# Graph attention in batches of steps: where in a batch the next batch's chain of the maximum begins

## The chip, the cores and the metric

One core of a Trainium2 chip runs the whole kernel as one program. The metric is the device time in microseconds (us), as the median over runs. The engines are PE (TensorE), DVE (VectorE), ACT (ScalarE), POOL (GpSimd) and SP (SyncE); each runs its own instruction stream in order and waits on semaphores for the others.

## What is computed

A layer norm, a graph attention layer with two batch norms and a feed-forward network, another layer norm, and a mixture of six experts, top two, over 3125 nodes of 256 features. The part that matters here is the attention over 50000 edges, sorted by destination:

```
s = sum over channels of Q*K / sqrt(32)                  # per node and head (8 heads)
alpha = leaky_relu(s[src] + s[dst], 0.2)                 # per edge, self loops too
m = segment_max(alpha, dst)
e = exp(alpha - m[dst])
attn[dst] += V[src] * e          # and the sum of e per dst, by which it is divided
```

## The kernel before, in words

**Stages.** The program plans the steps (which edges belong to which window of 128 destination nodes), projects Q, K and V and writes a table of node rows to memory, runs the steps (`run_steps`, the subject here, from about 119 to 676 us), and then merges the attention, does the feed-forward network, the routing and the experts.

**Steps and batches.** A step is up to 128 edges of one window of nodes. 16 steps make a batch, and there are 26 batches (`SB`, `BATCHES`). For every step POOL gathers 128 rows of the node table, by source node, with one indirect transfer (line 600). The rows of a batch lie in one of three buffers (`RING`); from the fourth batch on, a gather waits for the sums (`home_done`) of the batch three before, four steps at a time.

**The sums.** For every step PE multiplies a one-hot matrix (edge to node of the window, made by ACT) with the rows, which ACT and DVE have scaled by the exponents: `sum_steps`, line 970, two matmuls of 272 columns into one of three banks. DVE then adds the bank to the window's home rows (`add_home`, line 756). So a sum waits for the add of three sums earlier, and an add for its sum and for the add before it. The messages (`messages`, line 835), rows times exponents, are made in groups of four steps.

**The chain of the maximum.** The exponents of a batch need the running maximum per destination and head over all edges, and that passes through the engines many times. While batch b is summed, the chain of batch x = b + 1 goes on, in this order:

1. ACT copies the scores of x out of the gathered rows (`copy_scores`, line 655; it waits until all 16 gathers of x have landed); PE transposes them (`transpose_scores`, line 920); ACT copies them back (`copy_scores_T`, 659).
2. DVE runs two scans for maxima within the steps (`local_maxima`, 762 to 764); PE moves the steps' ends together (`step_ends`, 944); DVE joins the steps (`join_steps`, 779 to 784); PE spreads the result (`step_outer`, 948, 949).
3. DVE runs the two scans again with it (`run_maxima`, 790 to 795); PE transposes back (`transpose_back`, 953).
4. DVE adds source and destination scores (`edge_scores`, 807 to 810; the latter are looked up by PE in `look_up`, 936, and reduced by `dst_scores`, 799), applies the leaky slope (`leaky_scores`, 815 to 819) and subtracts the maximum (`exponents`, 826, 827); ACT takes the exponents (`exponent`, 669 to 672); DVE makes the change of the maximum (`changes`, 842) and the first messages of x; PE spreads the change (`spread_change`, 958).

Batch x then begins on DVE with `rescale` (852, 853) and its first sum.

**One-hots.** ACT makes the one-hots of the batch after next (`make_hot`, 644 and 647: four instructions and one, per group of four steps), PE transposes those of x (`transpose_hot`, 927), ACT copies them (`copy_hot`, 665), and ACT also makes the float32 copy of those of b that the sums use, group by group in two buffers (`home_hot`, 679): group g waits until the sums of group g - 2 are done.

**Order.** There is no scheduler: the order on ACT, DVE and PE within a batch is written out by hand in the three functions called `batch`. A wait holds up all that stands behind it on its engine.

Of the kernel before, what the change touches and what calls it, by code (L numbers as in the profile page):

```python
# [46 lines left out]
RING = 3  # L47
# [436 lines left out]
def run_steps(nc, a, io, keep, plan, home, wts, vself):  # L484
# [92 lines left out]
    def more(b, n):  # L577

        return not isinstance(b, int) or b + n < BATCHES
# [56 lines left out]
    @block.scalar  # L636
    def _(act):
        def make_hot(x, k, g):

            if past(x, RING):  # L640
                act.wait_ge(hotT_done, x * NG - RING * NG + g + 1)
            apart(act, act_passed)
            for s in range(G):
                last = nc.scalar.activation(away[:, g % 2, s, :], plan["iota"][:], ACT.Abs, bias=plan["negRel"][:, bass.ds(x * SB + g * G + s, 1)])  # L644
            last.then_inc(away_ready, 1)
            act.wait_ge(away_ready, x * NG + g + 1)
            nc.scalar.activation(hot16[:, k, g, :, :], away[:, g % 2, :, :], ACT.Relu, bias=1.0, scale=-1.0).then_inc(hot_ready, 1)  # L647

        def copy_scores(x, k, r):

            for g in range(NG):
                act.wait_ge(gathered[k][g], r * (16 * G) + 16 * G)
            if past(x):
                act.wait_ge(arg_ready, x)
            nc.scalar.copy(ss[:], rows[k][:, :, D:ROW]).then_inc(ss_ready, 1)  # L655

        def copy_scores_T(x):
            act.wait_ge(ssT_done, x + 1)
            nc.scalar.copy(ssT[:], psS).then_inc(ssT_ready, 1)

        def copy_hot(x, g):
            act.wait_ge(hotT_done, x * NG + g + 1)
            if past(x) or g >= 2:
                act.wait_ge(sd_done, x * NG + g - 1)
            nc.scalar.copy(hotT[:, g % 2, :, :], psHot[g % 2][:]).then_inc(hotT_ready, 1)  # L665

        def exponent(x, k):
            act.wait_ge(was_ready, x + 1)
            nc.scalar.activation(ratio[:], wasr[:], ACT.Exp).then_inc(ratio_ready, 1)
            act.wait_ge(arg_ready, x + 1)  # L670
            nc.scalar.activation(psExp[:], ar[:], ACT.Exp).then_inc(exp_ready, 1)  # L671
            nc.scalar.activation(rows[k][:, :, D:ROW], ar[:], ACT.Exp).then_inc(exp_ready, 1)

        def home_hot(b, k, g):

            if past(b) or g >= 2:
                act.wait_ge(home_done, b * SB + g * G - G)
            act.wait_ge(hot_ready, b * NG + g + 1)
            nc.scalar.copy(hotHome[:, g % 2, :, :], hot16[:, k, g, :, :]).then_inc(home_hot_ready, 1)  # L679

        def batch(b, k, r):
            x, kx = b + 1, (k + 1) % RING
            home_hot(b, k, 1)
            if more(b, 1):
                copy_scores(x, kx, r + (k + 1) // RING)
                copy_hot(x, 0)
                copy_hot(x, 1)
                copy_scores_T(x)
            home_hot(b, k, 2)
            if more(b, 2):  # L690
                make_hot(b + 2, (k + 2) % RING, 0)
                make_hot(b + 2, (k + 2) % RING, 1)
            if more(b, 1):
                copy_hot(x, 2)
                copy_hot(x, 3)
            home_hot(b, k, 3)
            if more(b, 2):
                make_hot(b + 2, (k + 2) % RING, 2)
            if more(b, 1):
                home_hot(x, kx, 0)  # L700
                exponent(x, kx)
            if more(b, 2):
                make_hot(b + 2, (k + 2) % RING, 3)
        run_edges(act)
        for g in range(NG):
            make_hot(0, 0, g)
        for g in range(NG):
            copy_hot(0, g)
        copy_scores(0, 0, 0)
        copy_scores_T(0)  # L710
        make_hot(1, 1, 0)
        make_hot(1, 1, 1)
        exponent(0, 0)
        home_hot(0, 0, 0)
        make_hot(1, 1, 2)
        make_hot(1, 1, 3)
        in_rounds(act, batch)

    LINKS = 15

    @block.vector
    def _(dve):
# [132 lines left out]
        def batch(b, k, r):  # L855

            x, kx = b + 1, (k + 1) % RING
            w0 = windows(mybir.EngineType.DVE, b, 0)
            rescale(b, w0[0])
            add_home(b, k, 0, w0[0])  # L860
            messages(b, k, 1)
            add_home(b, k, 1, w0[1])
            add_home(b, k, 2, w0[2])
            if more(b, 1):
                local_maxima(x)
            w1 = windows(mybir.EngineType.DVE, b, 1)
            add_home(b, k, 3, w0[3])
            messages(b, k, 2)
            add_home(b, k, 4, w1[0])
            if more(b, 1):  # L870
                join_steps(x, kx)
            add_home(b, k, 5, w1[1])
            add_home(b, k, 6, w1[2])
            if more(b, 1):
                run_maxima(x)
            w2 = windows(mybir.EngineType.DVE, b, 2)
            add_home(b, k, 7, w1[3])
            messages(b, k, 3)
            add_home(b, k, 8, w2[0])
            if more(b, 1):  # L880
                dst_scores(x)
            add_home(b, k, 9, w2[1])
            if more(b, 1):
                edge_scores(x)
            add_home(b, k, 10, w2[2])
            if more(b, 1):
                leaky_scores(x, kx)
            w3 = windows(mybir.EngineType.DVE, b, 3)
            add_home(b, k, 11, w2[3])
            if more(b, 1):  # L890
                exponents(x)
            add_home(b, k, 12, w3[0])
            if more(b, 1):
                changes(x)
            add_home(b, k, 13, w3[1])
            if more(b, 1):
                messages(x, kx, 0)
            add_home(b, k, 14, w3[2])
            add_home(b, k, 15, w3[3])

        local_maxima(0)
# [12 lines left out]
    def _(pe):  # L914
# [36 lines left out]
        def transpose_back(x):  # L951
            pe.wait_ge(runT_ready, x + 1)
            nc.tensor.transpose(psS, runT[:], ident[:]).then_inc(run_done, 1)
# [19 lines left out]
        def batch(b, k, r):  # L973
# [5 lines left out]
            sum_steps(b, k, 0, 2)  # L979
            transpose_hot(x, kx, 0)  # L980
            transpose_hot(x, kx, 1)
            transpose_scores(x)
            w0, w1 = (windows(mybir.EngineType.PE, x, g) for g in (0, 1))
            sum_steps(b, k, 2, 4)
            look_up(x, 0, w0)
            sum_steps(b, k, 4, 6)
            step_ends(x)
            look_up(x, 1, w1)
            w2, w3 = (windows(mybir.EngineType.PE, x, g) for g in (2, 3))
            sum_steps(b, k, 6, 8)  # L990
            step_outer(x)
            transpose_hot(x, kx, 2)
            transpose_hot(x, kx, 3)
            sum_steps(b, k, 8, 9)
            look_up(x, 2, w2)
            look_up(x, 3, w3)
            sum_steps(b, k, 9, 10)
            transpose_back(x)
            sum_steps(b, k, 10, 12)
            sum_steps(b, k, 12, 16)  # L1000
            spread_change(x)

# [910 lines left out]
```

## Time and profile before

| | |
|---|---|
| median of 3 runs | 1130.13 us (1129.2 to 1131.16) |
| the profiled execution | 1130.74 us, its span 1129.0 us |
| mean granted clock of PE | 0.875 of full speed |
| busy, share of the span | PE 73%, DVE 63%, POOL 49%, ACT 44% |
| gathers of the steps on POOL (line 600) | 416, 396.8 us |
| sums on PE (line 970) | 832 matmuls, 308.0 us |
| adds on DVE (line 756) | 416, 180.0 us |
| messages on DVE (line 835) | 104, 126.3 us |

The profile is of one execution. The span runs from its first instruction to its last; the shares of busy time are means over all stages, and the steps fill a little less than half of the span. In a timeline an entry may stand for several like instructions (x4), and the bracket behind it tells how long its engine was idle ahead of it and what ended that. PEld is the loading of weights on PE, which overlaps its matmuls.

### The profile page before, as it was taken

Reading aid. Unit: us, or ns where it says so; the run is one execution under the profiler, and the core shown is the slowest. Engines: PE = TensorE matmul, PEld = TensorE weight load, DVE = VectorE, ACT = ScalarE, POOL = GpSimd, SP = SyncE. Lnnn points to the kernel's source line nnn. Section 1 sums busy time; section 2 is a strip of 40 time slices with the busy share of each in tenths; the row PEclk is TensorE's granted clock in tenths of the full one; section 3 lists DMA queues with packets and bytes.
Section 4 is the critical chain, followed back from the end, with each engine's and each line's share of the span. In section 5 each row is a group of like instructions: output and inputs, shape, how many; then the busy total and the mean of one; then the engine's idle time right before and its main releaser. Section 6 shows DMA issues by size and latency. Waiting matters only on the chain. (4 is left out here: it accounts for less than half of the span.)

```text
span 1129.0 us, 14790 instructions
## 1 busy us (share of the span) xinstructions
PE 828.1 (73%) x3636; PEld 530.9 (47%) x3636; DVE 706.4 (63%) x1899; ACT 494.7 (44%) x1198; POOL 558.7 (49%) x591
## 2 busy tenths in 40 slices
PE   4699357776777878767777675799967159999950
PEld 2366234443444444444444433344454148888840
DVE  7666448787787887878878788822265932222226
ACT  0233666565665656656566511121143024444410
POOL 2011677777777777777777504000000037777730
PEclk9899559899988898998889896999978569999985
DMA  5011754344333344344343300260011012322338
GB/s 170 14 48 48 189 178 108 109 108 110 107 108 109 108 109 108 107 110 110 107 110 109 87 0 1 88 222 0 1 50 67 0 47 94 94 94 94 94 120 267
DMA packets 66873, 107.36 MB, mean 95 GB/s; under 512 B 16473, under 2 KB 49262, under 8 KB 66798
## 3 DMA queue, kind: packets, MB, share of 16 engines
q0 software_dynamic: 25728, 71.99, 22.7%
q1 hardware_dynamic: 41070, 34.50, 9.6%
q8 instruction: 31, 0.51, 0.2%
q14 instruction: 44, 0.36, 0.1%
HBM read 88.73 MB, written 17.72 MB: 94 GB/s over the span
## 5 line engine op out<-in xcount | busy, mean ns | idle before, releaser
L600 POOL DMA_INDIRECT steps_rows<-node_table,plan_step_srcI x416 | 396.8, 954 | 135.5 <-issue 114.2
L970 PE MATMUL steps_psHome<-steps_rows,steps_hotHome 128*128 128x272 f32 x832 | 308.0, 481 | 64.4 <-DVE edges_home L756 33.9
L756 DVE TENSOR_TENSOR edges_home<-edges_home,steps_psHome 128x272 f32 x416 | 180.0, 433 | 96.9 <-PE steps_psHome L970 71.4
L970 PEld LDWEIGHTS steps_psHome<-steps_rows,steps_hotHome 128*128 128x128 f32 x832 | 151.7, 216 | 151.1 <-DVE edges_home L756 85.5
L644 ACT ACTIVATE steps_away<-plan_iota,plan_negRel 128x128 bf16<-128x128 f32 x416 | 132.0, 389 | 0.0
L835 DVE TENSOR_TENSOR steps_rows<-steps_rows,steps_psExp 128x1024 f32<-128x1024 f32 x104 | 126.3, 1214 | 0.3 <-ACT steps_psExp L671 0.3
L1705 POOL DMA_INDIRECT experts_xg<-x_rows,dense_gatherI x60 | 67.8, 1129 | 109.4 <-POOLq L1884 91.5
L679 ACT CAST steps_hotHome<-steps_hot 128x512 f32<-128x512 bf16 x104 | 64.2, 617 | 66.2 <-PE steps_psHome L970 66.2
L1712 POOL DMA_INDIRECT expert_rows<-experts_zo,dense_scatterI x60 | 59.6, 993 | 36.4 <-DVE experts_zo L1766 26.4
L251 PE MATMUL project_psQKV<-nodes_wqkv,project_xnT_ring 128*128 128x512 f32 (+1 forms) x200 | 69.9, 493 | 0.0
L647 ACT ACTIVATE steps_hot<-steps_away 128x512 bf16<-128x512 bf16 x104 | 65.5, 630 | 3.3
L1766 DVE TENSOR_TENSOR experts_zo<-experts_psE,dense_eb 128x256 f32<-128x256 f32 x60 | 25.5, 425 | 66.0 <-PE experts_psE L1822 66.0
L665 ACT COPY steps_hotT<-steps_psHot 128x512 bf16<-128x512 bf16 x104 | 55.7, 586 | 18.5 <-PE steps_psHot L927 18.5
L1758 DVE COPY experts_wbuf<-dense_ew 128x1028 f32 x30 | 20.8, 697 | 68.5 <-ACT experts_h L1739 67.7
L1739 ACT ACTIVATE experts_h<-experts_psB,experts_wbuf 128x256 f32<-128x256 f32 x60 | 28.4, 473 | 70.8 <-PE experts_psB L1811 70.8
L1811 PE MATMUL experts_psA<-experts_xgT,experts_wbuf 128*128 128x256 f32 x240 | 58.6, 388 | 0.8 <-ACT experts_xgT L1730 0.8
L1822 PE MATMUL experts_psE<-dense_ew,experts_h 128*128 x240 | 56.9, 380 | 0.7 <-ACT experts_h L1739 0.7
L1811 PE MATMUL experts_psB<-experts_h,experts_wbuf 128*128 128x256 f32 x240 | 57.2, 382 | 0.0
L920 PE MATMUL steps_psJoin<-all_ident,steps_ss 128*128 128x128 f32 x26 | 9.2, 353 | 64.8 <-ACT steps_ss L655 64.8
L165 POOL COPY all_xnT<-project_xnT_ring 128x256 f32 (+1 forms) x25 | 10.0, 400 | 90.8 <-ACT project_xnT_ring L185 90.8
L1811 PEld LDWEIGHTS experts_psA<-experts_xgT,experts_wbuf 128*128 128x128 f32 x240 | 46.6, 195 | 7.7 <-issue 1.1
L1251 PE MATMUL ffn_psF<-all_xnT,all_w 128*128 (+2 forms) x112 | 45.7, 562 | 5.5 <-DVE all_xnT L1279 5.5
(301 smaller groups left out, 1267.8 us busy)
## 6 DMA issues: line engine op xcount, KB each, us to landing
steps_rows<-node_table,plan_step_srcI POOLq DMA_INDIRECT x416, 2.8
experts_z<-expert_rows SPq DMA_DIRECT2D x12, 512.0 KB, 8.8
node_table<-project_qkv SPq DMA_DIRECT2D x25, 132.0 KB, 1.7
edges_x_rows<-node_table SPq DMA_DIRECT2D x1, 3200.0 KB
edges_x_rows<-in_x_dram SPq DMA_DIRECT2D x1, 3072.0 KB
dense_xN<-in_x_dram SPq DMA_DIRECT2D x1, 3072.0 KB
dense_ew<-in_L_ffn_expert_w_dram SPq DMA_DIRECT2D x4, 768.0 KB
x_rows<-route_x SPq DMA_DIRECT2D x6, 512.0 KB, 2.9
```

The lines of the kernel that those rows point to most:

```text
L251: last = nc.tensor.matmul(psQKV[k][:, lo:hi], xnT_ring[:, k, c * P:(c + 1) * P], wqkv[:, c, lo:hi], start=(c == 0), stop=(c == DC - 1))
L600: pool.indirect_dma_start(rows[b % RING][:, s, 0:ROW], None, io["table"], bass.IndirectOffsetOnAxis(plan["srcI"][:, b * SB + s:b * SB + s ...
L644: last = nc.scalar.activation(away[:, g % 2, s, :], plan["iota"][:], ACT.Abs, bias=plan["negRel"][:, bass.ds(x * SB + g * G + s, 1)])
L647: nc.scalar.activation(hot16[:, k, g, :, :], away[:, g % 2, :, :], ACT.Relu, bias=1.0, scale=-1.0).then_inc(hot_ready, 1)
L679: nc.scalar.copy(hotHome[:, g % 2, :, :], hot16[:, k, g, :, :]).then_inc(home_hot_ready, 1)
L756: nc.vector.tensor_tensor(h, h, psHome[(k * SB + s) % BANKS][:, 0:HOME], ALU.add).then_inc(home_added, 1)
L835: nc.vector.tensor_tensor(v, v, ex, ALU.mult).then_inc(msg_ready, 1)
L970: nc.tensor.matmul(psHome[(k * SB + s) % BANKS][:, 0:HOME], hotHome[:, s // G % 2, s % G, :], rows[k][:, s, :], start=True, stop=True).the ...
L1705: pool.indirect_dma_start(xg[:, i % GRING, b, :], None, io["x2"], bass.IndirectOffsetOnAxis(gatherI[:, col:col + 1], 0)).then_inc(gathered ...
L1712: pool.indirect_dma_start(io["mixed"], bass.IndirectOffsetOnAxis(scatterI[:, col:col + 1], 0), zo[:, i % 2, b, :], None).then_inc(zo_out[i ...
L1811: last = nc.tensor.matmul(ps[o][:, 0:S], wbuf[:, i % 2, lo:lo + P], src[:, i % 2, c, :], start=(c == 0), stop=(c == DC - 1))
L1822: last = nc.tensor.matmul(psE[b][:, 0:D], h2[:, i % 2, c, b * P:(b + 1) * P], ew3[:, bass.ds(e, 1), c, :].rearrange("p a n -> p (a n)"), s ...
```

## The change

In batch b, with x = b + 1:

- On ACT, `copy_scores` and `copy_scores_T` of x go from behind the second home group to behind the fourth, ahead of `copy_hot` 2 and 3. `copy_hot` 2 and 3 go behind the fourth home group as well. The two groups of one-hots made behind the third home group stay where they are, and so stand ahead of the copy of the scores.
- On PE, `transpose_scores` goes from behind sum 1 to behind sum 7, `step_ends` from behind sum 5 to behind sum 8, `step_outer` from behind sum 7 to behind sum 9, `transpose_back` from behind sum 9 to behind sum 11.
- On DVE, `local_maxima` goes from behind add 2 to behind add 7, `join_steps` from behind add 4 to behind add 8, `run_maxima` from behind add 6 to behind add 10 (and behind `dst_scores`, which goes from behind add 8 to behind add 9), `edge_scores` from behind add 9 and `leaky_scores` from behind add 10 to behind add 12, `exponents` from behind add 11 to behind add 13, `changes` and the first messages of x from behind adds 12 and 13 to behind add 14.

No instruction is added or taken away.

```diff
--- before.py
+++ after.py
@@ -682,18 +682,18 @@
             x, kx = b + 1, (k + 1) % RING
             home_hot(b, k, 1)
             if more(b, 1):
-                copy_scores(x, kx, r + (k + 1) // RING)
                 copy_hot(x, 0)
                 copy_hot(x, 1)
-                copy_scores_T(x)
             home_hot(b, k, 2)
             if more(b, 2):
                 make_hot(b + 2, (k + 2) % RING, 0)
                 make_hot(b + 2, (k + 2) % RING, 1)
+            home_hot(b, k, 3)
             if more(b, 1):
+                copy_scores(x, kx, r + (k + 1) // RING)
+                copy_scores_T(x)
                 copy_hot(x, 2)
                 copy_hot(x, 3)
-            home_hot(b, k, 3)
             if more(b, 2):
                 make_hot(b + 2, (k + 2) % RING, 2)
             if more(b, 1):
@@ -861,41 +861,39 @@
             messages(b, k, 1)
             add_home(b, k, 1, w0[1])
             add_home(b, k, 2, w0[2])
-            if more(b, 1):
-                local_maxima(x)
             w1 = windows(mybir.EngineType.DVE, b, 1)
             add_home(b, k, 3, w0[3])
             messages(b, k, 2)
             add_home(b, k, 4, w1[0])
-            if more(b, 1):
-                join_steps(x, kx)
             add_home(b, k, 5, w1[1])
             add_home(b, k, 6, w1[2])
-            if more(b, 1):
-                run_maxima(x)
             w2 = windows(mybir.EngineType.DVE, b, 2)
             add_home(b, k, 7, w1[3])
+            if more(b, 1):
+                local_maxima(x)
             messages(b, k, 3)
             add_home(b, k, 8, w2[0])
             if more(b, 1):
-                dst_scores(x)
+                join_steps(x, kx)
             add_home(b, k, 9, w2[1])
             if more(b, 1):
-                edge_scores(x)
+                dst_scores(x)
             add_home(b, k, 10, w2[2])
             if more(b, 1):
-                leaky_scores(x, kx)
+                run_maxima(x)
             w3 = windows(mybir.EngineType.DVE, b, 3)
             add_home(b, k, 11, w2[3])
+            add_home(b, k, 12, w3[0])
+            if more(b, 1):
+                edge_scores(x)
+                leaky_scores(x, kx)
+            add_home(b, k, 13, w3[1])
             if more(b, 1):
                 exponents(x)
-            add_home(b, k, 12, w3[0])
+            add_home(b, k, 14, w3[2])
             if more(b, 1):
                 changes(x)
-            add_home(b, k, 13, w3[1])
-            if more(b, 1):
                 messages(x, kx, 0)
-            add_home(b, k, 14, w3[2])
             add_home(b, k, 15, w3[3])
 
         local_maxima(0)
@@ -979,24 +977,24 @@
             sum_steps(b, k, 0, 2)
             transpose_hot(x, kx, 0)
             transpose_hot(x, kx, 1)
-            transpose_scores(x)
             w0, w1 = (windows(mybir.EngineType.PE, x, g) for g in (0, 1))
             sum_steps(b, k, 2, 4)
             look_up(x, 0, w0)
             sum_steps(b, k, 4, 6)
-            step_ends(x)
             look_up(x, 1, w1)
             w2, w3 = (windows(mybir.EngineType.PE, x, g) for g in (2, 3))
             sum_steps(b, k, 6, 8)
-            step_outer(x)
+            transpose_scores(x)
             transpose_hot(x, kx, 2)
             transpose_hot(x, kx, 3)
             sum_steps(b, k, 8, 9)
+            step_ends(x)
             look_up(x, 2, w2)
             look_up(x, 3, w3)
             sum_steps(b, k, 9, 10)
+            step_outer(x)
+            sum_steps(b, k, 10, 12)
             transpose_back(x)
-            sum_steps(b, k, 10, 12)
             sum_steps(b, k, 12, 16)
             spread_change(x)
```

## Rows read from the trace of the kernel before

**Rows 1.** The gathers' own line: count, duration in ns min/median/max, first and last start.

```profile
L600 POOL DMA_INDIRECT steps_rows<-node_table,plan_step_srcI x416: 942/946/1302, 118.8 to 641.0; - x139
```

**Rows 2.** Waits from 160 to 676 us: waiting, waited for, total us, times, longest.

```profile
ACT steps_ss L655 <- DMA steps_rows<-node_table,plan_step_srcI: 80.7, 25, 4.9
...
PE steps_psJoin L920 <- ACT steps_ss L655: 64.8, 25, 4.3
```

**Rows 3.** Timeline of the last batches: start us, us, engine, line, operation, idle before.

```profile
645.14 0.30 ACT L655 COPY steps_ss<-steps_rows 128x128 f32<-128x128 f32 x1 [4.90 <-DMA steps_rows<-node_table,plan_step_srcI]
...
661.67 1.68 PE L970 MATMUL steps_psHome<-steps_rows,steps_hotHome 128*128 128x272 f32 x6 [0.79 <-issue]
...
669.58 0.44 DVE L756 TENSOR_TENSOR edges_home<-edges_home,steps_psHome 128x272 f32 x1 [0.21 <-PE steps_psHome L970]
...
675.61 0.44 DVE L756 TENSOR_TENSOR edges_home<-edges_home,steps_psHome 128x272 f32 x1 [0.21 <-DVE edges_home L756]
```

**Rows 4.** Timeline, one batch near 400 us, columns as before.

```profile
401.04 0.44 DVE L756 TENSOR_TENSOR edges_home<-edges_home,steps_psHome 128x272 f32 x1
401.39 1.21 DVE L835 TENSOR_TENSOR steps_rows<-steps_rows,steps_psExp 128x1024 f32<-128x1024 f32 x1
...
402.52 0.43 DVE L756 TENSOR_TENSOR edges_home<-edges_home,steps_psHome 128x272 f32 x1
...
402.94 0.33 PE L920 MATMUL steps_psJoin<-all_ident,steps_ss 128*128 128x128 f32 x1 [2.01 <-ACT steps_ss L655]
...
403.71 2.10 PE L970 MATMUL steps_psHome<-steps_rows,steps_hotHome 128*128 128x272 f32 x4 [0.44 <-issue]
...
406.37 1.27 ACT L644 ACTIVATE steps_away<-plan_iota,plan_negRel 128x128 bf16<-128x128 f32 x4
...
408.21 1.26 ACT L644 ACTIVATE steps_away<-plan_iota,plan_negRel 128x128 bf16<-128x128 f32 x4
...
411.44 0.63 ACT L679 CAST steps_hotHome<-steps_hot 128x512 f32<-128x512 bf16 x1
411.96 1.28 ACT L644 ACTIVATE steps_away<-plan_iota,plan_negRel 128x128 bf16<-128x128 f32 x4
...
419.14 1.16 PE L970 MATMUL steps_psHome<-steps_rows,steps_hotHome 128*128 128x272 f32 x4 [0.79 <-issue]
...
420.13 0.61 PE L927 MATMUL steps_psHot<-steps_ident,steps_hot 128*128 128x128 bf16 x8
```

**Rows 5.** Timeline, the chain of batch 0 with no sums beside it.

```profile
144.52 0.30 ACT L655 COPY steps_ss<-steps_rows 128x128 f32<-128x128 f32 x1 [0.16 <-DMA steps_rows<-node_table,plan_step_srcI]
...
146.73 0.25 DVE L764 TENSOR_TENSOR steps_ends<-plan_of_step,steps_local 128x32 f32<-128x32 f32 x1
...
147.34 0.14 DVE L779 COPY steps_ahead<-steps_ahead 8x1 f32<-8x1 f32 x1 [0.36 <-PE steps_psJoin L944]
...
148.97 0.19 DVE L790 TENSOR_TENSOR steps_picked<-steps_psJoin,plan_of_step 128x32 f32<-128x32 f32 x1 [0.38 <-PE steps_psJoin L949]
...
150.99 0.29 DVE L809 TENSOR_TENSOR steps_am<-steps_psJoin,steps_sd 128x128 f32<-128x128 f32 x1 [0.39 <-PE steps_psJoin L953]
...
151.88 0.27 DVE L819 TENSOR_TENSOR steps_rows<-steps_psJoin,plan_isLast 128x128 f32<-128x128 f32 x1
...
152.89 1.22 DVE L835 TENSOR_TENSOR steps_rows<-steps_rows,steps_psExp 128x1024 f32<-128x1024 f32 x1 [0.35 <-ACT steps_psExp L671]
...
154.75 2.18 PE L970 MATMUL steps_psHome<-steps_rows,steps_hotHome 128*128 128x272 f32 x4
...
156.73 1.06 PE L927 MATMUL steps_psHot<-steps_ident,steps_hot 128*128 128x128 bf16 x8
```

**Rows 6.** Busy time by stretch (PE, PEld, DVE, ACT, POOL), granted clock, DMA.

```profile
403.70:407.50 3.80, 3.79 (x12) 2.55 (x12) 2.00 (x6) 1.98 (x7) 2.89 (x4) 0.55 0.41 108
```

**Rows 7.** Timeline of PE alone, another batch.

```profile
503.77 0.33 PE L920 MATMUL steps_psJoin<-all_ident,steps_ss 128*128 128x128 f32 x1 [1.51 <-ACT steps_ss L655]
504.54 1.16 PE L970 MATMUL steps_psHome<-steps_rows,steps_hotHome 128*128 128x272 f32 x4 [0.43 <-DVE edges_home L756]
```

## The prediction

> **What bounds the kernel now.** I read the page first, then the gathers' line, the waits, and the timeline of one batch, of the first and of the last. The gathers on POOL start 416 times between 118.8 and 641.0 us [rows 1], which is (641.0 - 118.8) / 415 = 1.258 us from start to start, 0.946 of it the instruction and 0.30 the pause behind each; 16 of them make a batch, 20.13 us. There is no hole in this series, so POOL sets the pace of the loop. The other engines follow it: 25 times ACT stands at the copy of the scores until the rows have landed, 80.7 us in all, and PE stands behind ACT at the transpose of the scores for 64.8 us in all, 2.6 a batch [rows 2]. That wait falls between the second and the third sum of the batch before. Behind the last gather (start 641.0 [rows 1], its rows used from 645.14) come 14 sums of batch 24 with the chain of batch 25 among them, up to the first sum of batch 25 at 661.67, and then 16 sums up to the end of the last add at 675.61 + 0.44 = 676.05 [rows 3]. This tail of 30.9 us is the only part of the loop that gathers don't pace. What comes behind it is the same code before and after, and moves with it.
>
> **The change, first part: the wait moves.** No instruction is added or removed. On ACT the copy of the scores goes behind the copy of the fourth group of one-hots, on PE the transpose of the scores goes behind sum 7, on DVE the chain begins behind add 7. No gather and no SP transfer is moved. A gather waits for the sums of three batches earlier; those sums come sooner in relation to it, so POOL gets no new wait. What is now queued behind the waiting copy on ACT: the two late copies of one-hots, one group of one-hots, the next home group and the exponents; behind the waiting transpose on PE: all of the sums from 8 on, and so DVE's adds. If POOL still paces, the batch stands eight sums in when the rows land, not two, and the tail is shorter.
>
> **Second part: the chain with less beside it.** I walk from the copy of the scores (time 0) to the first sum of the next batch. Batch 0 shows the chain with no sums beside it [rows 5], the steady batch shows what is put between [rows 4].
> - Copy to the last step of the local maxima: 146.73 - 144.52 = 2.21, and 0.2 for that step.
> - Messages of group 3 and add 8: 402.52 - 401.39 = 1.13 and 401.39 - 401.04 = 0.35, so the join starts at 3.9. The step ends need 147.34 - 146.73 = 0.61 and hide behind the messages.
> - Join to the run maxima alone: 148.97 - 147.34 = 1.63. Add 10 now stands ahead of the run maxima, and its sum 10 stands behind the outer product on PE: about 0.7 for a sum (an estimate, from two in 1.16 [rows 4]) and 0.35 for the add, less 0.3 that overlaps: 0.75. Run maxima at 6.3. Add 9 and the sum over the destination scores lie in the hole.
> - Run maxima to the maximum per edge alone: 150.99 - 148.97 = 2.02. Add 12 stands ahead of it and sum 12 behind the transpose back: 1.0 more. 9.3.
> - To the last leaky step 151.88 - 150.99 = 0.89; to the messages alone 152.89 - 151.88 = 1.01, with 0.3 for add 13 (add 14 hides in ACT's exponents): 11.5. The messages' own 1.21 and 0.1 to the first sum: 12.8.
> - PE ran at half clock there (two sums in 2.18 [rows 5], against 1.16 [rows 4]); at full clock its three transposes and small products save about 0.2: **12.6 us**. Bounds: 154.75 - 144.52 = 10.2 if all that is put between were hidden, 13.9 if nothing were (seven adds and a message more, 7 x 0.35 + 1.13).
> Before, the same way took 661.67 - 645.14 = 16.5 [rows 3], so this half of the loop gains 3.9 us.
>
> **Third part: what is late next.** From the first sum to the next copy of the scores ACT now has a series of its own. It waits for sums 0 to 3: two sums and the eight transposes of one-hots, 420.13 + 0.61 - 419.14 = 1.60, and two sums of 1.16 [rows 4]. Then the third home group 0.52 (411.96 - 411.44), two groups of one-hots at 408.21 - 406.37 = 1.84 each, the fourth home group 0.52, and only then the copy: 1.60 + 1.16 + 0.52 + 3.68 + 0.52 = **7.5 us**. Before, these one-hots were made behind the copy and lay beside the chain. DVE's own way, to add 7, is little shorter: the last batch reaches it 669.58 - 661.67 = 7.9 behind its first sum [rows 3], less 0.65 because add 15 now goes ahead of it.
> So one turn takes 12.6 + 7.5 = 20.1 us without any wait for gathers, against 20.13 from the gathers. The 2.6 us of room per batch are used up, and whatever else is late counts 23 times.
>
> **The clock.** The granted clock was 0.55 from 403.70 to 407.50, near its lower level of 1.2 GHz [rows 6], behind a wait of PE of 2.01 us, and two sums took 2.10 there against 1.16 [rows 4]; behind a wait of 1.51 it did not fall, and two sums took 1.16 [rows 7]. Changed, PE has no single wait of 2 us, but it is thinly used twice: from the end of sum 15 to the first sum of the next batch (some 3 us with only the small product of the change in it), and ahead of the transpose of the scores (some 1.3 us). If the clock falls at the first place, the stretch of sums 0 to 3 is hit: from 3.04 + 2.10 (batch 0, half clock: 156.73 + 1.06 - 154.75 [rows 5]) to 1.60 + 1.16, so 2.4 us at most and 0 at least; one slow stretch of 3.8 us covers about half, some 1.2. If it falls at the other, the transposes, sum 8 and the look-ups are slower, some 0.8. I take a fall in four turns of ten, 0.4 us, between one in each turn ([rows 4, 6] show what nearly every batch shows now) and none (as in rows 7). A turn of **20.5 us**. The Trainium skill (TensorE: Matmul & The Clock Gate, section "A second HAM failure mode: psum-queue depth-cycling") tells of a kernel whose clock swings because the engine idles briefly and often between groups of matmuls; no run here shows it yet, and it is the second rival.
>
> **The sum.** The first copy in the loop: 154.75 + 3.04 + 2.10 + 4.72 (ACT's series) = 164.6. 23 turns T lead to the copy for batch 24. Batch 24 makes no one-hots, so its turn is 12.6 + 7.1 = 19.7 (sum 7 sets it, a little ahead of its add at 7.9 - 0.65). Then 12.6 for the last chain and 676.05 - 661.67 - 0.65 = 13.7 for the last batch. End = 210.6 + 23 T. With T = 20.5: 682.1, 6.0 us behind 676.05. Even is T = 20.24. The profiled execution took 1130.74 (span 1129.0), the median of the runs 1130.13, 0.6 less; 6.0 on the median gives **1136 us**.
>
> **Rivals.**
> 1. *POOL still paces.* If the clock stays up, T is 20.1, the copy meets the landing, and only the tail changes: 645.14 + 12.6 + 13.7 = 671.5, 4.6 us earlier: 1125.5. It decides at T = 20.13. For it: the walk at full clock gives just that, and the clock held after 1.51 us. Against it: it needs every piece of the walk hidden as assumed, with no room. The Trainium skill (Perfetto Trace Analysis, section "What 'DMA-bound' means") says a kernel can be bound by the sequencer that issues its DMAs, whose track is then solid; the gathers before are so, and by that rule the loop can't get longer while that track stays solid: this rival.
> 2. *The clock swings each turn,* at both places: T = 21.2 to 21.4, the end at 698 to 703, 22 to 27 us later: 1152 to 1157. For it: some 3 us of PE with next to nothing. Against it: sums 0 to 3 and 12 to 15 are dense.
> 3. *It cancels.* T between 20.14 and 20.34, within 2.3 us of before: 1128 to 1132.
>
> **Numbers.** Forecast (T 20.34 to 20.9) 0.37, rival 1 0.29, rival 3 0.14, rival 2 0.20. Range: from 1125, the tail's gain with nothing against it, to 1155, where most of rival 2 is in. A measurement of this kernel tells about 0.2%, 2.3 us, from no change: faster 0.29, same 0.14, slower 0.57. Faster and slower both have weight; the likeliest case alone spans 1132 to 1146.
>
> **What would show it.** The starts of the copy of the scores (line 655 before) 20.5 apart, not 20.1, with little idle for gathers ahead of them; the way from copy to first sum near 12.6; one-hots (line 644) right ahead of the fourth home group and the copy; gathers with their last start still near 641; the end of the last add near 682. Copies 20.13 apart with a wait for the gathers left would be rival 1, and sums 0 to 3 at half clock in each batch rival 2. Wrong would be the walk if the chain took over 13.5 at full clock, or if ACT's series were not what the copy waits for.

## The result and the profile after

The changed kernel takes 1172.62 us (median, 1168.78 to 1173.87), the kernel before on the same chip 1130.39 (1129.2 to 1131.16): a ratio of 1.037, interval 1.035 to 1.039, 42.2 us slower. The sign was forecast; the size was not: 1172.62 lies 17.6 us above the upper end of the range. The profiled execution took 1172.69 us (span 1170.9).

The gathers of the changed kernel (the line that answers to [rows 1]; under it, idle time of POOL ahead of them, us and times, and what ended it):

```profile
L600 POOL DMA_INDIRECT steps_rows<-node_table,plan_step_srcI x416: 940/946/1133, 118.6 to 663.9; - x139
...
  PE steps_psHome L968: 35.6, 38
```

The series that paced the loop now has holes. From start to start it takes (663.9 - 118.6) / 415 = 1.314 us where it took 1.258, and POOL stands 35.6 us for sums of PE. The same line of the kernel before has 12.2:

```profile
  PE steps_psHome L970: 12.2, 40
```

The waits of the changed kernel from 160 to 676 us (waiting, waited for, total us, times, longest), to be read beside [rows 2]:

```profile
ACT steps_ratio L669 <- DVE steps_was_arg L826: 97.4, 23, 4.3
...
DVE edges_home L756 <- PE steps_psHome L968: 74.8, 123, 1.3
...
PE steps_psJoin L918 <- ACT steps_ss L655: 37.5, 24, 2.2
...
PE steps_psJoin L951 <- DVE steps_runT L795: 25.1, 23, 1.1
```

The first row of [rows 2] has no successor: the copy of the scores never waits for gathers any more. PE still waits for that copy, 1.6 us a batch instead of 2.6. ACT waits 4.2 us a batch for the arguments of the exponents, which is the chain on DVE, and DVE waits for PE's sums 123 times. The kernel before had this last row too:

```profile
DVE edges_home L756 <- PE steps_psHome L970: 70.8, 45, 5.5
```

The total is nearly the same, but 45 waits of 1.6 us have become 123 of 0.6: five adds in each batch now stand and wait for their sum, and the steps of the chain stand behind some of them.

Busy time by stretch in the changed kernel, columns as in [rows 6] (stretch, length, PE, PEld, DVE, ACT, POOL, granted clock, DMA share, GB/s). The first row is the loop from the copy of the scores for batch 1 to that for batch 24, the next two are single turns, then come three pieces of the first of them and, for each of the two, the stretch from 8 to 4 us ahead of the next copy, in which sums 0 to 3 of the next batch lie (in the second turn sums 0 and 1 began 1.1 us before it, at 440.93):

```profile
163.49:668.89 505.40, 388.33 (x1702) 252.31 (x1702) 378.95 (x1035) 293.01 (x760) 361.58 (x381) 0.74 0.38 103
...
405.81:426.91 21.10, 15.38 (x74) 10.04 (x74) 16.49 (x46) 12.73 (x34) 15.19 (x16) 0.84 0.39 104
426.91:450.02 23.11, 18.80 (x74) 12.19 (x74) 16.91 (x46) 12.78 (x35) 15.89 (x17) 0.63 0.36 98
...
405.80:410.60 4.80, 3.42 (x27) 2.28 (x27) 4.03 (x13) 3.40 (x10) 3.66 (x4) 0.98 0.41 106
410.60:417.70 7.10, 6.01 (x16) 3.88 (x15) 4.64 (x18) 0.62 (x1) 4.75 (x6) 0.53 0.36 96
417.70:426.91 9.21, 5.94 (x35) 3.88 (x34) 7.84 (x18) 8.73 (x23) 6.78 (x8) 1.00 0.40 109
...
418.91:422.91 4.00, 2.91 (x21) 2.38 (x22) 3.47 (x8) 3.64 (x9) 3.04 (x4) 1.00 0.41 113
...
442.02:446.02 4.00, 4.00 (x22) 2.94 (x21) 2.41 (x5) 1.90 (x5) 2.36 (x3) 0.68 0.39 108
```

The same loop of the kernel before:

```profile
160.92:623.63 462.71, 347.84 (x1702) 206.07 (x1702) 369.91 (x1035) 291.78 (x759) 350.60 (x369) 0.90 0.40 109
```

A turn was 462.71 / 23 = 20.12 us and is 505.40 / 23 = 21.97. The instructions are as many as before (1702 on PE, 1035 on DVE), but PE is busy with them for 40 us more, at a clock of 0.74 instead of 0.90. The three pieces tell where the clock is lost. In the first turn it is up at the transpose of the scores and until the outer product (0.98). It is 0.53 in the chain from there to the end of sum 15, and 1.00 behind that. That stretch of the chain, 4.8 to 11.9 us behind each copy, is at 0.50 to 0.55 in all 24 turns. The second place is sums 0 to 3: 1.00 in 13 turns, as at 418.91, and 0.57 to 0.68 in ten, as at 442.02. The 13 turns take 20.7 to 21.4 us, 274.96 in all or 21.15 each; the ten take 22.8 to 23.2, 230.44 in all or 23.04 each. (274.96 + 230.44 = 505.40.) In 16 of the 23 turns the fall in the chain begins sooner than in the first: there the stretch from 2.5 to 4.8 us behind the copy, with the look-ups, sum 9 and the outer product, is at 0.50 too. Of the 13 turns, the seven with this early fall take 21.31 us each, the other six 20.97.

This is the timeline of the first turn (start us, us, engine, line, operation, idle before), with the last copy and the last add of the loop under it:

```profile
405.81 0.29 ACT L655 COPY steps_ss<-steps_rows 128x128 f32<-128x128 f32 x1
406.16 0.33 PE L918 MATMUL steps_psJoin<-all_ident,steps_ss 128*128 128x128 f32 x1 [1.13 <-ACT steps_ss L655]
...
410.18 0.43 PE L946 MATMUL steps_psJoin<-steps_join_max,plan_to_head 8*128 8x32 f32 x2 [0.45 <-DVE steps_join_max L784]
410.66 2.18 PE L968 MATMUL steps_psHome<-steps_rows,steps_hotHome 128*128 128x272 f32 x4
...
412.08 0.44 DVE L756 TENSOR_TENSOR edges_home<-edges_home,steps_psHome 128x272 f32 x1 [1.10 <-PE steps_psHome L968]
...
412.43 0.18 DVE L790 TENSOR_TENSOR steps_picked<-steps_psJoin,plan_of_step 128x32 f32<-128x32 f32 x1
...
413.93 0.48 PE L951 MATMUL steps_psJoin<-all_ident,steps_runT 128*128 128x128 f32 x1 [1.09 <-DVE steps_runT L795]
...
415.53 0.44 DVE L756 TENSOR_TENSOR edges_home<-edges_home,steps_psHome 128x272 f32 x1 [0.77 <-PE steps_psHome L968]
...
415.89 0.28 DVE L807 TENSOR_TENSOR steps_at<-steps_ss,steps_sd 128x128 f32<-128x128 f32 x1
...
419.60 1.16 PE L968 MATMUL steps_psHome<-steps_rows,steps_hotHome 128*128 128x272 f32 x4 [0.80 <-issue]
...
426.91 0.29 ACT L655 COPY steps_ss<-steps_rows 128x128 f32<-128x128 f32 x1
...
690.40 0.29 ACT L655 COPY steps_ss<-steps_rows 128x128 f32<-128x128 f32 x1
...
717.91 0.44 DVE L756 TENSOR_TENSOR edges_home<-edges_home,steps_psHome 128x272 f32 x1 [0.21 <-DVE edges_home L756]
```

The outer product is done at about 410.7 and the run maxima could begin (their first step is the row of L790). But add 10 stands ahead of them on DVE and waits for sum 10, which PE issues behind the outer product and which takes 1.09 us at the low clock: the run maxima begin at 412.43. Then the other way round: PE stands for 1.09 us until the chain gives it the transpose back, and the steps on the edges (L807) stand behind add 12, which waits for sum 12 behind that transpose. So this part of the loop stretches with PE's clock.

### The profile page after: what moved, and what is told of

It reads as the page before. It is cut to its first block and busy times, and to the rows that moved or that the text cites. A ratio compares the mean times of both kernels' runs of the same rounds, so it can differ in the third digit from the quotient of the medians.

```text
span 1170.9 us, 14790 instructions
## 1 busy us (share of the span) xinstructions
PE 872.4 (75%) x3636; PEld 580.8 (50%) x3636; DVE 716.6 (61%) x1899; ACT 496.0 (42%) x1198; POOL 557.8 (48%) x591
## 5 line engine op out<-in xcount | busy, mean ns | idle before, releaser
L968 PE MATMUL steps_psHome<-steps_rows,steps_hotHome 128*128 128x272 f32 x832 | 345.1, 550 | 37.7 <-issue 27.0
L968 PEld LDWEIGHTS steps_psHome<-steps_rows,steps_hotHome 128*128 128x128 f32 x832 | 191.8, 259 | 92.6 <-issue 37.1
L669 ACT ACTIVATE steps_ratio<-steps_was_arg 1x8 f32<-1x8 f32 x26 | 5.4, 208 | 107.4 <-DVE steps_was_arg L826 107.4
```

Of the source, the lines that this page charges most:

```text
L968: nc.tensor.matmul(psHome[(k * SB + s) % BANKS][:, 0:HOME], hotHome[:, s // G % 2, s % G, :], rows[k][:, s, :], start=True, stop=True).the ...
```

## The experiments

Two theories to begin with. *Clock*: the steps at full clock fit into 20 us as walked, and the clock is all of the loss. *Series on ACT*: the one-hots that now stand ahead of the copy are what is too long. Later a third: *order on DVE*, by which the low clock costs as much as it does because chain steps stand behind adds that wait for sums. Edits are to the changed kernel unless another is named; turns are a loop's length from the 1st to the 24th copy of the scores, by 23.

### e1_filled: small transposes in PE's waits

The fillers are more work on PE, into a tile that no output reads. They are 40 a batch (10, 4, 10, 10 and 6), not the 34 that the expectation counts.

```diff
+        def warm(n):
+            for _ in range(n):
+                nc.tensor.transpose(psHot[1][:, 0, :], ident16[:], ident16[:])
...
             sum_steps(b, k, 6, 8)
+            warm(10)
             transpose_scores(x)
...
+            warm(4)
             step_outer(x)
             sum_steps(b, k, 10, 12)
+            warm(10)
             transpose_back(x)
             sum_steps(b, k, 12, 16)
+            warm(10)
             spread_change(x)
+            warm(6)
```

> The changed kernel, with 34 transposes of a constant added on PE per batch, into a bank that nobody reads then: 10 ahead of the transpose of the scores, 4 ahead of the outer product, 10 ahead of the transpose back, 10 ahead of the product of the change, 6 behind it. They lie where PE waits. Theory (the clock falls in every turn, and that is what the turn is longer by): the granted clock in the steps goes from about 0.72 to near 1, a turn from 21.97 to 20.1 to 20.4 us, the whole from 1172 to between 1126 and 1136. Rival (the chain is as long by itself, through the trips between the engines, and the clock is only a sign of PE's waits): the turn stays near 21.5 to 22 and the whole at 1165 us or more, or longer, since the fillers stand ahead of the chain's own products.

1136.32 us against 1129.63, ratio 1.006 (1.004 to 1.007): of 42 us, 36 are gone with 920 matmuls more. The loop and two of its turns:

```profile
164.27:634.91 470.64, 382.47 (x2622) 274.22 (x2622) 377.43 (x1035) 292.94 (x761) 356.40 (x376) 0.92 0.40 109
...
368.54:388.95 20.41, 16.77 (x114) 12.05 (x114) 16.44 (x46) 12.73 (x34) 15.54 (x17) 0.92 0.40 110
388.95:408.83 19.88, 15.24 (x114) 10.94 (x114) 16.39 (x46) 12.74 (x34) 15.01 (x17) 1.00 0.39 107
```

The clock is 0.92 and a turn 470.64 / 23 = 20.46. Sums 0 to 3 now have the full clock in 22 turns of 23, and the chain (4.5 to 11 us behind the copy) is at 0.74 in most. The one turn with full clock throughout, the last row, takes 19.88 us, of which the chain from the copy to the first sum (at 401.52) takes 401.52 - 388.95 = 12.57: the walk's 20.1 and 12.6 hold there. By that one turn the loss of the changed kernel can be split: in each of 23 turns 21.15 - 19.88 = 1.27 us for the chain, 29 us, and in ten of them 23.04 - 21.15 = 1.89 more for sums 0 to 3, 19 us. Together 48 us, which is 505.40 - 23 x 19.88.

### e2_hots_behind: the one-hots behind the copy

```diff
             home_hot(b, k, 2)
-            if more(b, 2):
-                make_hot(b + 2, (k + 2) % RING, 0)
-                make_hot(b + 2, (k + 2) % RING, 1)
             home_hot(b, k, 3)
...
                 copy_hot(x, 3)
             if more(b, 2):
-                make_hot(b + 2, (k + 2) % RING, 2)
+                make_hot(b + 2, (k + 2) % RING, 0)
+                make_hot(b + 2, (k + 2) % RING, 1)
             if more(b, 1):
                 home_hot(x, kx, 0)
+            if more(b, 2):
+                make_hot(b + 2, (k + 2) % RING, 2)
+            if more(b, 1):
```

The edit moves a little more than its expectation says: the first home group of the next batch now also stands ahead of the third group of one-hots.

> The changed kernel with one thing moved on ACT: the two groups of one-hots that stand between the third and the fourth home group are made behind the copy of the scores and the two copies of one-hots. If the series on ACT ahead of the copy is the only thing that the copy waits for, a turn gets shorter by up to 3.7 us. If sum 7 on PE is close behind it (its end came about 0.3 us before the fourth home group in the turn that began at 405.81), it gets shorter by 0.3 to 0.6, the whole by 6 to 14 us, to 1158 to 1166. If the clock does most of it, the gain is of that second size, and the granted clock stays near 0.72.

1140.71 us, ratio 1.011 (1.009 to 1.013): 32 us are gone, far more than was expected. Its loop, and PE's wait for the copy:

```profile
162.08:634.46 472.38, 346.00 (x1702) 224.58 (x1702) 378.10 (x1035) 295.44 (x761) 357.57 (x377) 0.86 0.40 109
```

```profile
PE steps_psJoin L919 <- ACT steps_ss L655: 22.7, 25, 0.9
```

The turn is 20.54. The wait ahead of the transpose fell from 37.5 us to 22.7, and the clock rose from 0.74 to 0.86 with no filler: it now falls once in a turn, in the chain or at sums 0 to 3, not at the one always and the other often. So the order on ACT feeds back on the clock. That the shorter wait is what does it is argued from these numbers, not shown.

### e3_filled_and_hots: both

> Both edits of the two kernels above: fillers on PE, one-hots behind the copy. If the clock is what the turn is longer by, the loop is then shorter than the gathers' 20.13 us, the copy of the scores waits for the gathers again, and the whole comes to the end that the gathers allow, 4 to 5 us under the kernel before: 1125 to 1127. If the chain is long by itself: 1150 or more.

1135.58 us, ratio 1.005 (1.004 to 1.007), a turn of 20.45. A miss: the two gains don't add up, and the result is that of e1. Single turns go by where the clock falls: 19.7 to 19.8 us where it falls nowhere, 20.2 to 20.7 where sums 0 to 3 have it low, 21.3 to 21.5 where the chain has. A fall in the chain costs 1.6 us here, with the fillers in it, and one at sums 0 to 3 about 0.6; that the latter is less than 1.89 because less of ACT's work stands between these sums and the copy is likely, not shown. The four turns at full clock, 19.7 to 19.8 us against 19.88 in e1, put the one-hots ahead of the copy at 0.2 us at most: as the main cause the series on ACT is out.

### e4_before_filled: fillers in the kernel before

```diff
             sum_steps(b, k, 0, 2)
+            warm(16)
             transpose_hot(x, kx, 0)
```

(edit to the kernel before, in its wait of 2 us)

> The kernel before the change with 16 of the same transposes on PE ahead of the transposes of one-hots, where PE waits for the copy of the scores. The clock should stay up more there, too. Where the gathers set the pace, that is worth nothing: within 2 us of the kernel before (1128 to 1132). If the fillers were worth something by themselves, or the clock set the pace before as well, it would be over 5 us faster, and the first kernel's gain would not be the change's own clock.

1128.78 us, ratio 1.000 (0.999 to 1.001). Fillers as such make nothing faster, but as a control it is weak, since they hardly raised the clock, to 0.91 from 0.90 (the row has the window of the loop before; e4's own, 161.04 to 623.46, is nearly the same):

```profile
160.92:623.63 462.71, 363.37 (x2070) 227.45 (x2070) 369.80 (x1035) 291.94 (x760) 350.61 (x369) 0.91 0.40 109
```

### e5_filled_in_chain and e6_filled_at_end: which fillers

e5 keeps the first three of e1's fillers (ahead of the transpose of the scores, the outer product and the transpose back), e6 the last two (around the spread of the change).

> The changed kernel with the fillers at three of the five places only, those inside the chain: 10 ahead of the transpose of the scores, 4 ahead of the outer product, 10 ahead of the transpose back. If the clock is lost inside the chain (in the turn that began at 405.81 PE was at the lower level from 410.6 to 417.7, from the outer product to the leaky scores), this does most of what all five did: 1136 to 1146. If it is lost where the prediction put it, between sum 15 and sum 3 of the next batch, it does little: over 1158.

> The changed kernel with the fillers at the other two places only: 10 ahead of the product of the change, 6 behind it, between sum 15 and the first sum of the next batch. If the prediction's place is the one, this does most: 1136 to 1146. If the chain is, it does little: over 1155, as the clock has fallen before.

e5: 1140.07 us against 1129.74, ratio 1.008 (1.006 to 1.011). e6: 1153.54, ratio 1.020 (1.016 to 1.024). The loop of e5 and then of e6:

```profile
163.75:637.45 473.70, 363.40 (x2254) 254.72 (x2254) 377.23 (x1035) 293.00 (x760) 358.69 (x378) 0.91 0.41 109
```

```profile
165.20:653.22 488.02, 394.65 (x2070) 264.71 (x2070) 378.58 (x1035) 293.24 (x760) 361.98 (x380) 0.78 0.40 107
...
349.42:353.42 4.00, 3.23 (x27) 2.52 (x25) 3.47 (x8) 3.64 (x9) 3.09 (x4) 1.00 0.44 114
...
362.22:367.22 5.00, 3.91 (x12) 2.56 (x12) 2.84 (x8) 0.62 (x1) 3.78 (x5) 0.50 0.37 104
```

e6 separates the two places. Its fillers keep sums 0 to 3 at a clock of 0.93 or more in all 23 turns (second row), while the chain stays at 0.50 to 0.56 in all (third row). It gains 19 us on the changed kernel, the 1.89 x 10 of the split above, and its turn of 21.22 is that of the 13 turns (21.15). The fillers in the chain (e5) raise the chain to 0.66 and more in all turns but one, and sums 0 to 3 to the full clock in all but two, though no filler stands there: 32 us, a turn of 20.60. So e5's fillers raise the clock at both places, and e6's at one. It isn't a rule that a full clock in the chain keeps it up at sums 0 to 3: in nine turns of e2 and 14 of e3 the chain has 1.00 and the four microseconds around sums 0 to 3 have 0.58 to 0.68.

### e9_order_alone: chain steps ahead of the adds on DVE

```diff
             dst_scores(x)
-            add_home(b, k, 10, w2[2])
-            if more(b, 1):
                 run_maxima(x)
+            add_home(b, k, 10, w2[2])
...
             add_home(b, k, 11, w2[3])
-            add_home(b, k, 12, w3[0])
             if more(b, 1):
                 edge_scores(x)
                 leaky_scores(x, kx)
-            add_home(b, k, 13, w3[1])
+            add_home(b, k, 12, w3[0])
             if more(b, 1):
                 exponents(x)
-            add_home(b, k, 14, w3[2])
+            add_home(b, k, 13, w3[1])
             if more(b, 1):
                 changes(x)
                 messages(x, kx, 0)
+            add_home(b, k, 14, w3[2])
             add_home(b, k, 15, w3[3])
```

> The changed kernel with only the order on DVE changed: run maxima ahead of add 10, scores per edge and leaky slope ahead of add 12, what follows one add earlier. No fillers, and the one-hots where the change has them. If the position of these two adds is by itself worth the walk's 1.75 us, less what the earlier start of the next part can't use, the turn goes from 21.97 to about 20.2 us and the whole to 1127 to 1134. If ACT's one-hots ahead of the copy hold the turn up once the chain is short, or the clock falls as before, it stays at 21 us or more: 1146 and above.

1123.97 us against 1130.3, ratio 0.995 (0.993 to 0.997): 48 us faster than the change as made, and 6.3 faster than the kernel before. The loop, and the stretch from its outer product on:

```profile
163.74:622.87 459.13, 363.73 (x1702) 230.49 (x1702) 376.18 (x1035) 296.98 (x760) 347.66 (x367) 0.81 0.40 109
...
405.00:408.70 3.70, 3.70 (x14) 2.42 (x13) 3.17 (x13) 0.80 (x2) 2.84 (x3) 0.50 0.39 106
```

A turn takes 459.13 / 23 = 19.96 us although the clock is only 0.81, below the 0.90 of the kernel before: in the chain it is still 0.50 in 20 turns of 24, as in the second row. At sums 0 to 3 it is up in all 23, with no filler. The waits that tell the two orders apart:

```profile
DVE edges_home L756 <- PE steps_psHome L967: 24.9, 101, 0.6
...
ACT steps_ss L655 <- DMA steps_rows<-node_table,plan_step_srcI: 16.1, 21, 1.2
```

DVE's wait for sums fell from 74.8 to 24.9 us, and ACT waits for the gathers again, 21 times: POOL paces the loop once more. One turn of it, with the last add of the loop under it:

```profile
401.98 0.30 ACT L655 COPY steps_ss<-steps_rows 128x128 f32<-128x128 f32 x1 [0.86 <-DMA steps_rows<-node_table,plan_step_srcI]
...
407.10 2.18 PE L967 MATMUL steps_psHome<-steps_rows,steps_hotHome 128*128 128x272 f32 x4
...
407.45 0.18 DVE L790 TENSOR_TENSOR steps_picked<-steps_psJoin,plan_of_step 128x32 f32<-128x32 f32 x1
...
409.78 0.28 DVE L807 TENSOR_TENSOR steps_at<-steps_ss,steps_sd 128x128 f32<-128x128 f32 x1
...
413.42 1.16 PE L967 MATMUL steps_psHome<-steps_rows,steps_hotHome 128*128 128x272 f32 x4 [0.80 <-issue]
...
422.14 0.30 ACT L655 COPY steps_ss<-steps_rows 128x128 f32<-128x128 f32 x1 [0.54 <-DMA steps_rows<-node_table,plan_step_srcI]
...
668.86 0.44 DVE L756 TENSOR_TENSOR edges_home<-edges_home,steps_psHome 128x272 f32 x1 [0.21 <-DVE edges_home L756]
```

Sums 10 and 11 take the same 2.18 us at the low clock, but the run maxima begin 0.35 behind their start (407.45 - 407.10), where they began 1.77 behind (412.43 - 410.66). From there to the steps on the edges it is 2.33 us against 3.46. The chain from copy to first sum takes 413.42 - 401.98 = 11.44 us against 419.60 - 405.81 = 13.79.

The order does two things at once. These are two turns of e9 that ended without a wait for gathers, one with the fall in the chain and one at full clock:

```profile
163.74:182.95 19.21, 15.48 (x74) 9.53 (x74) 15.90 (x44) 12.82 (x35) 14.39 (x16) 0.82 0.39 110
182.95:201.71 18.76, 13.35 (x74) 8.23 (x74) 16.28 (x45) 12.82 (x34) 14.18 (x15) 1.00 0.39 109
```

In the second, at full clock, the chain from copy to first sum takes 193.97 - 182.95 = 11.02 us, where the order of the change takes 12.57 (e1; nine turns of e2 with full clock in the chain, without fillers, take 12.55 to 12.66). So the order is worth 1.55 us at full clock, near the 1.75 that the walk had put on adds 10 and 12. And the fall in the chain still costs, but less: with it the chain takes 11.4 to 11.7 us, 0.4 to 0.7 more than at full clock, where in the changed kernel it takes 13.4 to 14.1, 0.9 to 1.5 more. That the fall doesn't show in e9's time is because a turn of 19.2 us is still under the gathers' 20.13.

### e7_order_filled and e8_order_plain: the order with the other edits

e7 is e3 with this order, e8 is e2 with it.

> The kernel with all fillers and the one-hots behind the copy, and on DVE the run maxima ahead of add 10 instead of behind it, the scores per edge and the leaky slope ahead of add 12 instead of behind it, and what follows one add earlier. The walk put 0.75 and 1.0 us on these two adds, for they wait for sums that PE issues behind the chain's own products. If that holds, a turn at full clock goes from 19.7 to about 18.4 us, the loop is shorter than the gathers' 20.13 with a slow stretch in it too, the copy of the scores waits for the gathers again, and the end comes 4 to 5 us before that of the kernel before the change: 1124 to 1127. If the two adds cost nothing there: 1133 to 1137, as without them.

> The same without fillers: one-hots behind the copy and the order on DVE. Without fillers the turn was 20.54 us with the one-hots moved alone. If the two adds are worth 1.3 us or more, the turn is under 20.13, and this is at 1125 to 1129, as PE's clock then falls only where the gathers wait. If PE's clock falls in the chain all the same and costs as before, 1130 to 1140.

e7: 1123.47 us against 1129.74, ratio 0.995 (0.993 to 0.997), a turn of 20.02. e8: 1125.14, ratio 0.995 (0.994 to 0.997), a turn of 20.03. In both ACT waits for gathers again (13.4 us in 15 waits, 16.5 in 20). With the order right, neither the fillers nor the place of the one-hots changes anything that can be told apart. e9 leaves both out and is the smallest edit of the three.

## Why the prediction was off, step by step

**The sum, with its terms as measured.** The first copy came at 163.49, forecast 164.6: -1.1. The 23 turns took 505.40 us, forecast 471.5: +33.9. The turn of batch 24 took 690.40 - 668.89 = 21.51, forecast 19.7: +1.8. From the last copy to the end of the last add, 717.91 + 0.44 = 718.35, it took 27.95, forecast 26.3: +1.65. Together +36.3, and 682.1 becomes 718.35, 42.3 behind the 676.05 of [rows 3]. The turn T is the term that was mis-sized.

**The step that failed: the clock.** "I take a fall in four turns of ten, 0.4 us." For the first place, sums 0 to 3, the frequency was near, ten turns of 23; each cost 1.89 us, over the "some 1.2" and inside the bound of 2.4. The second place is what failed, in frequency, extent and price. The clock falls in the chain in every turn, and that costs 1.27 us each time, not "some 0.8" in some. The price had only the transposes, sum 8 and the look-ups in it. A fall that early came in 16 turns and costs 21.31 - 20.97 = 0.34 us. The stretch that is low in every turn lies behind it, sums 10 to 15 with the chain's steps beside them: 20.97 - 19.88 = 1.09 us, on which the prediction had put nothing. The walk had put adds 10 and 12 ahead of steps of the chain, at 0.75 and 1.0 us with sums at full clock, and did not price them again at the low clock: in the trace add 10 alone waits 1.10 us and holds the run maxima for 0.35 more (their share of the 1.09 was not measured by itself). Per turn it comes to 1.27 + 1.89 x 10 / 23 = 2.09 us, where 0.4 was taken: 19.88 + 2.09 = 21.97.

**The walk, 12.6 and 7.5 us.** In the turn at clock 0.84 the chain took 13.79, of which the row at 0.53 covers 7.1, and ACT's series 426.91 - 419.60 = 7.31 at full clock. Together at full clock, 20.1 was forecast, and e1 and e3 show 19.7 to 19.9, with 12.57 for the chain in e1. So the walk's length holds at full clock, though the changed kernel has no such turn. What the prediction said would be seen was there in part only: the copy of the scores without idle time for gathers, yes; copies 20.5 apart (21.97), the last gather near 641 (663.9) and the last add near 682 (718.35), no.

**POOL gets no new wait.** Missed. Its last gather starts at 663.9, not near 641, and it stands for sums 35.6 us against 12.2. This follows from the lag and doesn't cause it: the copy of the scores never waits for a gather in the changed kernel, and in e9 the loop is back at the gathers' pace. The reason given, that the sums come sooner in relation to the gathers, held only so long as the loop kept their pace.

**The rivals.** The second, a swing in each turn, is what happened in kind. It was given 0.20 and T = 21.2 to 21.4, a price that ten of the turns passed by 1.4 to 1.8 us. The argument against it, that sums 0 to 3 and 12 to 15 are dense, did not hold: sums 12 to 15 themselves ran at the low clock in every turn. The Trainium skill (TensorE: Matmul & The Clock Gate, section "A second HAM failure mode: psum-queue depth-cycling") speaks of a clock that swings because PE idles briefly and often between groups of matmuls. The trace agrees, with 0.74 in the loop and pauses of 1.1 us ahead of the transposes of the scores and back, and with fillers in them the clock rose to 0.92 (e1). A pause doesn't always bring the fall, though: in the turn of e2 that began at 182.32 PE stood for 1.54 us ahead of the transpose back, and the clock was 1.00 to the end of the chain and fell only at sums 0 to 3. And what the swing cost depended on DVE's queue, as e9 shows.

The first rival, POOL still pacing with a shorter tail, was put at -4.6 us. For the change it did not come; e9 shows it: -6.3 us, its last add ending at 668.86 + 0.44 = 669.30, 6.75 ahead of 676.05. The Trainium skill (Perfetto Trace Analysis, section "What 'DMA-bound' means") counts the DMA sequencer among the things that can bind a kernel, and knows it by an issuing track that is solid. The kernel before and e9 agree, with a gather every 1.258 and 1.257 us; the changed kernel, with one every 1.314 us and 35.6 us of waits for sums, is no such case. The rival's condition, that the track stays solid, is what did not hold.

**What is shown and what isn't.** The low clock at its two places is what makes the changed loop longer than the walk: fillers that raise it take the loss back, at sums 0 to 3 alone (e6), or at both places (e5, e1), and single turns go by where the clock falls. The size of 48 us rests on one turn of e1 at full clock. The order on DVE is shown to shorten the chain by 1.55 us at full clock and to lower the price of a fall in it (e9); both together let the loop fit under the gathers' pace. What adds 10 and 12 are worth apart was not run. The order also ends the fall at sums 0 to 3, and why it does is open, as is why the clock falls in the chain and why e2 raised it so far.

## What to carry to other kernels

When a step of a latency chain is put on an in-order engine behind an add that waits for PE, price that add at PE's low clock and for every turn, not at the clock of the rows before: the place of a few adds was the difference between 6 us gained and 42 lost. When a wait for the pacing engine is removed, compare the new loop's length with the pace (20.1 against 20.13 here), and if there is no room left, order the queues so that the chain's steps stand ahead of the bulk work. What a low clock costs depends on who stands behind PE where it falls, and on the room that is left: the fall in the chain cost 1.27 us a turn in the changed kernel, and in e9 some 0.5 that the gathers' pace hid.

## What was unexpected of the hardware

The same 74 matmuls of a turn kept PE busy for 15.38 us in one turn and 18.80 in the next, at 0.84 and 0.63 granted clock, with nothing different in the program; the two kinds of turn alternate irregularly through the loop. Small transposes in PE's waits, which add 920 matmuls to a loop, lowered the busy time of PE there from 388.33 to 382.47 us, while the clock rose from 0.74 to 0.92. And moving one-hots on ACT, with not one instruction of PE changed, raised it from 0.74 to 0.86.
